# Expert down products with tokens on the partitions, weights applied as they are added

## The diff under test

- Down products: the hidden features (128 by 128 tokens) are the loaded weights and the unit's down matrix is what moves, so a token tile comes out with tokens on the partitions. Each down product becomes eight of 128 columns. Two pairs of PSUM banks take turns by expert, and the units of one expert add up there.
- `add_weighted`: VectorE takes each of an expert's eight token tiles from PSUM, multiplies it by the weight of its partition and adds it to `x_tok`. The multiplication of hidden features by weights goes, and with it the split into parts, their transposes, the selector, the spread products and the transposes back.
- In the normed stage the logits come ahead of the transposes of the normalised tokens; the weights' transposes and the bias products become two turns among the experts; the scale of the first expert is applied ahead of the routing.
- The loops are unrolled; the gated ring has four slots of whole units in place of two.
- The filler matmuls at a stage's entry, 24 in one batch, become two batches of 18, the second behind the norm's statistics (in every stage that has them).

```diff
         self.turns = True
         ps, core = self.core.ps, self.core
-        for _ in range(idle):
-            pe.matmul(ps[:, 1, 0:P], core.ident16[:, :], core.ident16[:, :], start=True, stop=True)
+        for part in range(2 if idle else 0):
+            if part:
+                pe.wait_ge(*self.steps(2 * NT))
+            for _ in range(idle):
+                pe.matmul(ps[:, 1, 0:P], core.ident16[:, :], core.ident16[:, :], start=True, stop=True)
...
-                entry.on_tensor(pe, 24)
+                entry.on_tensor(pe, 18)
...
-    def parts_on_tensor(self, pe):
...
-        dve.tensor_tensor(parts[:, :, 2, :], rest[:, :, :], parts[:, :, 1, :], ALU.subtract)\
-           .then_inc(sig["parts_ready"].sem, 1)
-        dve.wait_ge(*sig["parts_turned"](1))
-        dve.wait_ge(*sig["zeroed"](1))
-        dve.tensor_copy(partsT[0:K3, :], ps[0:K3, self.bank + 1, :].bitcast(BF16)).then_inc(sig["parts_taken"].sem, 1)
...
+    def add_weighted(self, dve, e, t, product):
+        own = self.core.x_tok[:, t, :]
+        return dve.scalar_tensor_tensor(own, product, self.wt[:, t, e:e + 1], own, ALU.mult, ALU.add)
...
+    SLOTS = 4
...
+        GATE, UP, OUT = 0, 2, 4
+        routing = Routing(core, sb, sig, scores, NE, rule, bank=OUT + 2)
+        ring = sb("ring", [P, SLOTS, 3 * P])
         gate = sb("gate", [P, 2, 2, HALF])
-        up = sb("up", [P, 2, 2, HALF])
...
+                for n in range(SLOTS, units):
+                    unit_done(sp, n - SLOTS)
+                    sp.dma_start(ring[:, n % SLOTS, :], w["units"][n]).then_inc(unit_loaded[n % SLOTS].sem, 16)
...
-            def spread_weights(pe, n, e):
-                for h in range(2):
-                    pe.wait_ge(*sig["hidden_ready"](2 * n + h + 1))
-                    pe.matmul(ps[:, SPREAD + h, :], routing.sel[:, bass.ds(e * P, P)],
-                              routing.partsT[:, h * HALF:(h + 1) * HALF],
-                              start=True, stop=True).then_inc(sig["spread_ready"].sem, 1)
...
-            def products_down(pe, n, s, turn, last=False):
-                pe.wait_ge(*down_loaded[s](16 * turn + 16))
-                for h in range(2):
-                    pe.wait_ge(*sig["hidden_ready"](2 * n + h + 3))
-                    ins = pe.matmul(ps[:, Y + h, :], ring[:, s, 2 * P:3 * P], hid[:, s, h, :], start=False, stop=last)
...
+                def gate_and_up(n):
+                    if n >= units:
+                        return
+                    s = n % SLOTS
+                    pe.wait_ge(*unit_loaded[s](16 * (n // SLOTS) + 16))
+                    for h in range(2):
+                        cols = x_feat[:, h * HALF:(h + 1) * HALF]
+                        if n:
+                            pe.wait_ge(*sig["gate_taken"](2 * n + h - 1))
+                        pe.matmul(ps[:, GATE + h, :], ring[:, s, 0:P], cols, start=True, stop=True)\
+                          .then_inc(sig["gate_ready"].sem, 1)
+                        if n:
+                            pe.wait_ge(*sig["hidden_ready"](2 * n + h - 1))
+                        pe.matmul(ps[:, UP + h, :], ring[:, s, P:2 * P], cols, start=True, stop=True)\
+                          .then_inc(sig["up_ready"].sem, 1)
+                def down(n):
+                    e, u = n // per_expert, n % per_expert
+                    for h in range(2):
+                        pe.wait_ge(*sig["hidden_ready"](2 * n + h + 1))
+                        if u == 0 and e >= 2:
+                            pe.wait_ge(*sig["added"](2 * e + h - 3))
+                        if n == per_expert:
+                            pe.wait_ge(*sig["steps"](Routing.LOGITS_TAKEN))
+                        for t in range(4):
+                            last = pe.matmul(ps[:, OUT + 2 * (e % 2) + h, t * P:(t + 1) * P],
+                                             hid[:, n % 2, h, t * P:(t + 1) * P], ring[:, n % SLOTS, 2 * P:3 * P],
+                                             start=u == t == 0, stop=u == per_expert - 1, skip_group_check=True)
+                        if u == per_expert - 1:
+                            last.then_inc(sig["out_ready"].sem, 1)
+                        elif h == 1:
+                            last.then_inc(sig["unit_used"].sem, 1)
+                entry.on_tensor(pe, 18)
+                pe.wait_ge(*loaded(16))
...
-                pe.sem_inc(sig["hidden_used"].sem, 2)
-                pe.wait_ge(*loaded(32))
-                pe.wait_ge(*sig["zeroed"](2))
-                for h in range(2):
-                    pe.matmul(ps[:, Y + h, :], zero[:, 0:P], zero[:, :], start=True, stop=False)
                 routing.logits_on_tensor(pe)
-                gate_and_up(pe, 0, 0, 0)
-                routing.parts_on_tensor(pe)
-                pe.wait_ge(*sig["parts_taken"](1))
-                spread_weights(pe, 0, 0)
...
-                pe.wait_ge(*sig["y_copied"](1))
-                for t in range(NT):
-                    pe.transpose(ps[:, t // 4, t % 4 * P:(t % 4 + 1) * P], yT[:, t * P:(t + 1) * P],
-                                 core.ident[:, :]).then_inc(sig["y_turned"].sem, 1)
+                gate_and_up(0)
+                for n in range(units):
+                    gate_and_up(n + 1)
+                    down(n)
...
+                for n in range(units):
+                    for h in range(2):
...
+                def hidden(n):
+                    if n >= units:
+                        return
+                    for h in range(2):
+                        dve.wait_ge(*sig["gate_taken"](2 * n + h + 1))
+                        dve.wait_ge(*sig["up_ready"](2 * n + h + 1))
+                        if n >= 2:
+                            unit_done(dve, n - 2)
+                        dve.tensor_tensor(hid[:, n % 2, h, :], gate[:, n % 2, h, :], ps[:, UP + h, :], ALU.mult)\
+                           .then_inc(sig["hidden_ready"].sem, 1)
+                def add(e):
+                    for h in range(2):
+                        dve.wait_ge(*sig["out_ready"](2 * e + h + 1))
+                        if e:
+                            dve.wait_ge(*sig["added"](2 * e + h - 1))
+                        for t in range(4):
+                            last = routing.add_weighted(dve, e, 4 * h + t,
+                                                        ps[:, OUT + 2 * (e % 2) + h, t * P:(t + 1) * P])
+                        last.then_inc(sig["added"].sem, 1)
...
                 routing.on_vector(dve)
...
-                            dve.tensor_tensor(hid[:, s, h, :], up[:, s, h, :], ps[:, SPREAD + h, :], ALU.mult)\
...
-                for t in range(2):
-                    dve.wait_ge(*sig["y_turned"](4 * t + 4))
-                    xs = x_tok[:, 4 * t:4 * t + 4, :]
-                    dve.tensor_tensor(xs, xs, ps[:, t, :].rearrange("p (t f) -> p t f", t=4), ALU.add)
+                hidden(0)
+                for n in range(units):
+                    hidden(n + 1)
+                    if n % per_expert == per_expert - 1:
+                        add(n // per_expert)
...
 def normed_experts(core, w):
...
+    TURNS = (0, 1, 2, 3, "turn", 4, "bias", 5, 6, 7)
...
-        routing = Routing(core, sb, sig, NE, NE, "softmax")
+        HID, OUT = 0, 4
+        routing = Routing(core, sb, sig, NE, NE, "softmax", bank=OUT)
...
+        def out_bank(i, h):
+            return OUT + 2 * (i % 2) + h
+        def unit_done(engine, n):
+            e, u = n // U, n % U
+            if u == U - 1:
+                engine.wait_ge(*sig["out_ready"](2 * TURNS.index(e) + 2))
+            else:
...
+                def up(n):
+                    if n >= UNITS:
+                        return
+                    e, u = n // U, n % U
+                    if u == 0:
+                        pe.wait_ge(*mats_loaded[e % 2](16 * (e // 2) + 16))
+                    for h in range(2):
+                        if u == 0:
+                            pe.wait_ge(*sig["normed_ready"](2 * e + h + 1))
+                        if n >= 2:
+                            pe.wait_ge(*sig["relu_ready"](2 * n + h - 3))
+                        pe.matmul(ps[:, HID + 2 * (n % 2) + h, :], ring[:, e % 2, 0, u, :],
+                                  normed[:, e % 2, h * HALF:(h + 1) * HALF], start=True, stop=True)\
+                          .then_inc(sig["hid_ready"].sem, 1)
...
+                def may_write(i, h):
+                    if i == 0:
+                        pe.wait_ge(*sig["steps"](Routing.LOGITS_TAKEN))
+                    if i >= 2:
+                        pe.wait_ge(*sig["added"](2 * i + h - 3))
+                def down(n, i):
+                    e, u = n // U, n % U
+                    for h in range(2):
+                        pe.wait_ge(*sig["relu_ready"](2 * n + h + 1))
+                        if u == 0:
+                            may_write(i, h)
+                        for t in range(4):
```

(210 more changed lines are left out.)

149 lines of the change are left out of this document (30 added, 119 removed).

## The computation

```python
def _L3_ffn_ref(x, gate_w, ew1, ew2, ew3, sw1, sw2, sw3):   # 8 experts of 256 and a shared one
    top_v, top_i = jax.lax.top_k(x @ gate_w, 2)
    ...
    w = jnp.where(chosen, probs, 0.0)                       # softmax over the two chosen
    def one_expert(w1, w2, w3, we):
        return swiglu(x, w1, w2, w3) * we[..., None]        # (silu(x @ w1) * (x @ w2)) @ w3
    out = jax.vmap(one_expert, in_axes=(0, 0, 0, 2))(ew1, ew2, ew3, w).sum(0)
    return out + swiglu(x, sw1, sw2, sw3)

def _L1_ffn_ref(x, Wg, gamma, beta, W1, b1, W2, b2):        # 8 experts of 512, each with its own norm scale
    ...
    normed = xhat[None, :, :] * gamma[:, None, :] + beta[:, None, :]
    h = jax.nn.relu(jnp.einsum('end,edf->enf', normed, W1) + b1[:, None, :])
    out = jnp.einsum('enf,efd->end', h, W2) + b2[:, None, :] + xf[None, :, :]
    y = jnp.einsum('ne,end->nd', cw, out)
```

## Baseline

| what | value |
|---|---|
| time, median of three runs (lowest to highest) | 1575.95 us (1573.8 to 1585.93) |
| the profiled execution's own time, and its span | 1586.96 us, 1585.2 us |
| TensorE busy, share of the span | 1242.1 us, 78% |
| VectorE busy, share | 938.4 us, 59% |
| ScalarE busy, share | 554.7 us, 35% |
| mean granted TensorE clock, as a share of full speed | 0.897 |
| down products of the gated stages, passes and busy time | 208, 97.3 us |
| VectorE's multiplication by the spread weights, gated stages | 104, 66.4 us |

### Profiler output for the unedited kernel

One profiled execution on the slowest core, in us unless ns is written; L12 is line 12 of the kernel. 1 busy time (PEld: TensorE's weight loads), 2 busy tenths in 40 slices (PEclk: granted clock), 3 DMA queues, 4 the chain that ended last, 5 costly groups with the idle time before them and its releaser, 6 DMA issues. The chain is left out here.

```text
span 1585.2 us, 20048 instructions
## 1 busy us (share of the span) xinstructions
PE 1242.1 (78%) x6923; PEld 635.8 (40%) x6923; DVE 938.4 (59%) x1576; ACT 554.7 (35%) x821; POOL 194.8 (12%) x129
## 2 busy tenths in 40 slices
PE   5578998783555555799699936789989689997997
PEld 5334443331112113233444413344446347886443
DVE  2756445368998997654544497564448554442444
ACT  1344332252232331334244423443337433332332
POOL 0100000104665663000000001000000010000000
PEclk7689899787999999799699965898999799997999
DMA  1610011012443431700101005200110100000011
GB/s 41 152 22 27 24 35 47 33 56 66 144 147 119 147 132 50 169 2 1 35 27 40 20 0 139 32 18 24 35 34 1 57 0 1 1 1 19 24 36 33
DMA packets 56704, 78.99 MB, mean 50 GB/s; under 512 B 6881, under 2 KB 45417, under 8 KB 56498
## 3 DMA queue, kind: packets, MB, share of 16 engines
q1 hardware_dynamic: 56626, 77.94, 17.0%
HBM read 67.69 MB, written 10.22 MB: 49 GB/s over the span
## 5 line engine op out<-in xcount | busy, mean ns | idle before, releaser
L2251 PE MATMUL ps<-mb_hc,ident 128*128 128x512 f32 x256 | 126.9, 618 | 107.3 <-DVE mb_hc L2384 107.3
L2171 POOL TENSOR_TENSOR mb_dbu<-mb_du,mb_b_row 128x1024 f32<-128x1024 f32 x64 | 150.4, 2351 | 170.3 <-DVE ps L2378 87.5
L977 DVE TENSOR_REDUCE sa_mx<-ps 128x4 f32<-128x1024 f32 x96 | 116.6, 1223 | 88.9 <-PE ps L796 88.2
L1272 DVE TENSOR_TENSOR ff_up<-ff_gate,ps 128x512 f32<-128x512 f32 x104 | 71.2, 686 | 141.8 <-PE ps L1191 141.6
L2378 DVE TENSOR_TENSOR_SCAN ps<-ps,mb_dbu 128x1024 f32<-128x1024 f32 x64 | 147.1, 2298 | 12.0 <-ACT ps L2316 2.6
L899 ACT ACTIVATE sa_probs<-ps 128x1024 f32<-128x1024 f32 x96 | 98.3, 1024 | 124.6 <-PE ps L831 124.6
L2316 ACT ACTIVATE ps<-mb_delta,mb_a 128x1020 f32<-128x1020 f32 x64 | 71.4, 1115 | 167.6 <-DVE ps L2378 159.2
L1253 ACT ACTIVATE ff_gate<-ps 128x512 f32<-128x512 f32 x104 | 62.1, 597 | 189.6 <-PE ps L1188 189.6
L2251 PEld LDWEIGHTS ps<-mb_hc,ident 128*128 128x128 f32 x256 | 43.4, 189 | 190.6 <-DVE mb_hc L2384 159.8
L1188 PE MATMUL ps<-x_feat,ff_ring 128*128 128x512 f32 x208 | 111.1, 616 | 0.0
L1191 PE MATMUL ps<-x_feat,ff_ring 128*128 128x512 f32 x208 | 108.9, 606 | 0.0
(11 more groups left out here) (364 smaller groups left out, 2041.3 us busy)
## 6 DMA issues: line engine op xcount, KB each, us to landing
mb_b_row<-L1a_bc SPq DMA_DIRECT2D x32, 512.0 KB, 4.5
mb_c_row<-L1a_bc SPq DMA_DIRECT2D x32, 512.0 KB, 3.9
ne_ring<-in_L1f_mats SPq DMA_DIRECT2D x8, 512.0 KB, 3.3
sa_rows<-L0x_copies SPq DMA_DIRECT2D x4, 576.0 KB, 12.9
ff_ring<-in_L0f_units SPq DMA_DIRECT2D x18, 128.0 KB, 2.1
sa_rows<-L1x_copies SPq DMA_DIRECT2D x4, 576.0 KB, 11.1
sa_rows<-L2x_copies SPq DMA_DIRECT2D x4, 576.0 KB, 10.6
ff_ring<-in_L3f_units SPq DMA_DIRECT2D x18, 128.0 KB, 2.0
```

The lines of the kernel that those rows point to most:

```text
L977: dve.tensor_reduce(mx[:, u % 2, 2 * p:2 * p + 2, :].rearrange("p a t -> p (a t)"), ps[:, 2 * p:2 * p + 2, :].rearrange("p a (t k) -> p (a ...
L1272: dve.tensor_tensor(up[:, s, h, :], gate[:, s, h, :], ps[:, UP + h, :], ALU.mult)\
L2171: pool.tensor_tensor(dbu[:, h, :], du[:, r, h, :], b_row[:, u, :], ALU.mult)\
L2251: last = pe.matmul(ps[:, 4 + 2 * h + n, :], core.ident[:, :], hc[:, h, n * HALF:(n + 1) * HALF], start=False, stop=k // 2 % N == N - 1)
```

## Expected

The prediction took TensorE, whose rows follow without idle time, to set the pace in the gated-expert stages. Its terms, -18 + 3 - 10 - 7 - 8 - 12 = -52 us from 1576, gave 1524 us, range 1502 to 1550.

## On the chip

Faster: a run takes 3.2% less time than it did.

The changed kernel took 1529.76 us (median of 4 runs, 1517.68 to 1534.87) beside 1577.89 us for the kernel before (4 runs, 1573.8 to 1585.93): a ratio of 0.9678, 95% interval 0.9605 to 0.9751, so 3.2% or some 48 us less (39 to 62 by the interval).

A forecast was written before the change was run, and what follows sets the result against it.

The forecast's parts named there:

- Gated units: Gated-expert stages: spread passes (0.44 us) go, down product 1.71 to 1.81 us; 0.34 us gained a unit, about 18 us over 52.
- Weight loads in a row, the way to 1640 us: Down products: each 128-column pass waits out its 192 ns weight load, 84 units lose 114 us; chance of slower 0.05.
- The normed stage's stream: Normed stage: gains 8 x 0.44 us, loses 0.10 us on 32 units and 3 us of transposes and bias; about 3 us slower.
- The normed stage's head: Normed stage's 25 us head: parts, their transposes, turned weights and bias leave the way; first product some 10 us earlier.
- Gated heads: Heads of the gated stages: they lose the parts chain, by estimate 2.5 us each, together 7 us.
- Ends: Ends of four stages: 3.1 us of copy, transposes and adds shrink to the last additions, about 2 us each, 8 us.
- The filler: Heads of ten stages: second batch of filler products bridges the norm, 1 to 2 us a stage, 12 us, least certain term.

## Review

### Why the prediction was right, and where its terms missed

The kernel was forecast to drop from 1576 to 1524 us and took 1529.8 us. The main cause of the gain is that the expert stages have less in TensorE's way: with the stage entry's filler left as it was, they alone brought the kernel to 1536.4 us (ratio 0.9711), and by the profiles they went from 489.4 to 446.1 us. The second batch of filler alone brought 10 us (ratio 0.9937). That the total came within 6 us of the forecast is in part luck: the heads gained more than forecast, the units, the ends and the filler a little less, and the interval of the measured gain, 39 to 62 us, is wider than these misses. Term by term, by the profiles:

- **Gated units, forecast -18 us: the mechanism and the size held.** The step was that TensorE's passes alone set the unit's time, that the spread passes (0.44 us a unit) go and that the down product grows by 0.10 us. Measured: the down product went from 1.71 to 1.78 us, the unit from 5.58 to 5.22 us, and the bodies lost 16.3 us; what the first and last units of a stage gained lies in its head and end. That nothing else bounds the unit is shown by putting two such passes back: 0.43 us a unit, 19.7 us in the bodies, 1549.2 us for the kernel. VectorE's eight additions take 2.16 us from the first start to the last end, and they fit between its other work.
- **Weight loads in a row, the way to 1640 us: it did not come.** Each of the sixteen passes of a down product has a weight load of 192 ns, which would be 3.07 us if each were waited for; the product took 1.78 us, so the loads overlap the passes. (By the forecast's own terms that way adds up to about 1630 us; 1640 counts the 0.10 us by which the down products grow a second time.) The Trainium skill, page "TensorE: Matmul & The Clock Gate", section "Step-by-step: what each phase is for", says that TensorE pulls the next weight load ahead of the matmuls in flight where it targets the background weight buffer. The trace agrees as far as the pulling ahead goes, with 1.78 us for sixteen loads of 0.192 us; which buffer they went to it does not show.
- **The normed stage's stream, forecast +3 us: +2.3 us in its body**, the turns for weights and biases included.
- **The normed stage's head, forecast -10 us: it was mis-sized.** The first product came 13.1 us earlier. The forecast counted what leaves the way to the first product (parts, transposes, bias). The new order of logits and first scale, which the forecast left out, carries 6.1 us of it: with the old order put back, the first product came 18.2 us after the first transfer, beside 12.1 us, and 1.5 of the 6.1 us are logits at the lower clock. The rest, 7.0 us, is the dropped work, less than the 10 us forecast for it.
- **Gated heads, forecast -7 us without the filler: mis-sized too.** They lost 10.1 us with the filler as before (68.3 to 58.2 us). With both changes they lost 15.8 us in one profile, and 11.8 us in another whose gated stages and filler were the same. Beside the parts chain the head lost the spread passes of two units and the passes that cleared the output banks; how the 10.1 us divide among these no run shows.
- **Ends, forecast -8 us: -6.8 us**, from 3.4 to 3.5 us a stage to 1.65 to 1.94 us.
- **The filler, forecast -12 us as 1 to 2 us in each of ten stages: it brought 10 us when it was the only change, but not evenly.** With it alone, one of the eight stages outside the experts was 5.1 us shorter in the profile and one 2.6 us longer, and the normed stage's head grew by 2.1 us. In the last gated stage of the changed kernel the logits still ran at a granted clock of 0.50 (3.55 us, against 1.92 to 1.93 us at 1.00 in the three other expert stages). What decides in which stages the clock is up in time stays open.

Stage by stage the two profiles differ by 61 us in all, more than the 48 us of the medians, since the profiled execution of before was 9 us over its median and that of after 3.6 us under its own.

### What to carry to other kernels

When TensorE's stream sets the time, count passes at their spacing from start to start: a product cut into 128-column pieces cost 4% more here (1.78 for 1.71 us), which bought an output with tokens on the partitions and, with it, a weight that VectorE applies off the path, and no transposes back. Look as hard at a stage's head as at its loop: half of what the expert stages gained with the filler left alone (22.5 of 43.3 us) came from what stood ahead of the first down product. A faster step pays only where it lies on the path: in the normed stage logits of 1.92 in place of 3.55 us moved the first product by 0.7 us, since VectorE's norm bound the head. And size a change like the filler by the medians of many runs: the eight stages outside the experts took 1083.9 to 1092.1 us in four profiles of kernels with the same two batches.

### What the runs showed of the hardware

- The clock of a stage's head hangs on the gap in the norm. With one batch of filler TensorE sat idle for 2.29 us ahead of the transposes, and the normed stage's logits behind them ran at 1.2 GHz in 3.55 us. With a second batch the gap was cut into 1.08 and 0.38 us, and they took 1.92 us at 2.4 GHz (granted clock of that head 0.90). It did not work at every entry: in the last gated stage of the changed kernel the logits took 3.55 us all the same. The Trainium skill, page "TensorE: Matmul & The Clock Gate", section "What's actually happening", says that the throttled clock is the default and activity releases it; the trace agrees, with those 3.55 and 1.92 us.
- An fp32 pass with 128 moving columns and 128 new weight columns starts every 0.111 us at the higher clock (1.78 us over sixteen).
- An addition of 128 by 128 from PSUM with a weight for each partition shows 343 ns, but eight in a row take 2.16 us, 0.27 us each.
